# Layer normalisation at the end of a graph network layer: a small product formed on GpSimd, and another split of the scaling between ScalarE and VectorE

## The chip, the cores and the metric

The kernel runs on one core of a Trainium2 chip. The metric is the device time of one execution in microseconds (us), as the median of several runs. PE is TensorE (PEld its weight loads), DVE is VectorE, ACT is ScalarE, POOL is GpSimd, and SP is SyncE, which here only issues DMAs; "SPq" in a profile is SP's instruction queue.

## The reference

One layer of a graph network on 12,500 nodes of 128 features and 212,500 edges, then a residual sum and a layer normalisation without gain or shift:

```python
e = relu(bn(edge_attr @ ee_w1 + ee_b1, ee_g1, ee_bb1)) @ ee_w2 + ee_b2
h = h + segment_sum(e, dst)
z = h + segment_sum(h[src], dst)
z = relu(bn(z @ mlp_w1 + mlp_b1, mlp_g1, mlp_bb1))
z = relu(bn(z @ mlp_w2 + mlp_b2, mlp_g2, mlp_bb2))
out = layernorm(x + z)    # (v - mean) / sqrt(var + 1e-5), per node
```

## The kernel before, in words

Statistics of the edges, the edge network with its window sums, the node rows, the gather and sum over edges, and two dense layers with their batch statistics run one after the other, each in a block of its own. The last block, the only one that the change touches apart from one constant, is the layer normalisation. It works on 25 chunks of 512 nodes (the last has 212), with features on the partitions, and every engine runs its own program; semaphores alone tie them together. For each chunk c, with s = c modulo 8:

- SP loads the chunk of the transposed input (`load`, L1041, the DMA on L1043) into one of four buffers, and later stores the finished chunk (`store`, L1045, the DMA on L1047).
- ACT applies scale, shift and relu of the last batch normalisation (`relu`, L1116, the work on L1118).
- POOL adds the loaded input (`add_x`, L1056, the work on L1060) and counts `residual` up.
- PE turns the 512 columns into rows by four transposes into PSUM bank s (`to_rows`, L1066; they are recorded on the helper's line L629).
- DVE takes four `bn_stats` (`measure`, L1079), then four `bn_aggr` (`aggregate`, L1087), which give mean and variance of 4 x 128 nodes.
- ACT takes the square root (`root`, L1124). DVE forms the reciprocal (L1094) and then, in the small product on L1096, minus mean times reciprocal (`invert_and_shift`), and counts `ln_ready`.
- The scaling (`normalize`): four operations of 128x128 from PSUM into one of four staging buffers. ACT does it for even chunks (L1135), DVE for odd ones (L1107). It counts `normed_even` or `normed_odd`.

The order on each engine comes from `lagging` (L605): the program of an engine is a list of steps, and in turn c the k-th step is made for chunk c - k; `between` is an empty step. So DVE's turn c is: statistics of c, aggregation of c-1, reciprocal and product of c-4, scaling of c-5 if that is odd. ACT's turn c is: relu of c, root of c-4, scaling of c-7 if that is even. SP's turn c is: load c, then wait for chunk c-8 to be scaled and store it:

```python
lagging(sp, [load] + 7 * [between] + [store], BANKS)
lagging(dve, [measure, aggregate, between, between, invert_and_shift, normalize], BANKS)
lagging(act, [relu] + 3 * [between] + [root] + 2 * [between] + [normalize], BANKS)
```

SP issues in order, so the load of chunk c+9 stands behind the store of chunk c. The first eight turns are written out, turns 8 to 23 are a loop of two passes of eight turns, and the last turns are written out again.

Of the kernel before, what the change touches and what calls it, by code (L numbers as in the profile page):

```python
# [25 lines left out]
ALU = mybir.AluOpType  # L26
# [3 lines left out]
P = 128  # L30
# [31 lines left out]
PER = 4  # L62
# [23 lines left out]
def build(nc, a):  # L86
    with ExitStack() as ctx:
        def sb(name, shape, dt=F32):
            return ctx.enter_context(nc.sbuf_tensor(name, shape, dt))

        def sem(name):
            return ctx.enter_context(nc.semaphore(name))
# [79 lines left out]
        summed = sb("summed", [P, 2, CHUNK])  # L172
        quarters = summed[:, 0, 0:SPLITS * D]
        key = summed[:, 1, 0:DENSE * MIXED]
        ln = sb("ln", [P, 8 * PER * 11])
        src_dense = ln[:, 0:DENSE * MIXED].bitcast(I32)
        ln_parts = ln[:, 0:8 * PER * 6].rearrange("p (s k v) -> p s k v", s=8, k=PER)
# [21 lines left out]
        with nc.Block() as block:  # L199
# [50 lines left out]

            @block.gpsimd
            def _(pool):
                pool.memset(eps[:], EPS).then_inc(cleared, 1)
                pool.memset(ones, 1.0).then_inc(cleared, 1)
                pool.memset(wide[:], 0.0).then_inc(cleared, 1)
                pool.memset(ones_bf[:], 1.0).then_inc(cleared, 1)
                pool.memset(table[:, 0, 0:NT], 0.0).then_inc(cleared, 1)
                pool.wait_ge(base_ready, 2)
                pool.memset(table[:, 1, 0:NT], 0.0).then_inc(cleared, 1)
# [362 lines left out]
        def by_parity(c, s):  # L622

            return c + 2 - s % 2
# [340 lines left out]
        BANKS = 8  # L965

        staged_out, staged_relu = rows[:, :, 0:CHUNK], rows[:, :, CHUNK:2 * CHUNK]
        for layer in range(2):
# [64 lines left out]
        xr_in, out_done = ([sem(f"{n}{s}") for s in range(4)] for n in ("xr_in", "out"))  # L1033
        relu2, residual, turned2, ln_stat, measured, rooted, ln_ready = (
            sem(n) for n in ("relu2", "residual", "turned2", "ln_stat", "measured", "rooted", "ln_ready"))
        normed = [sem("normed_even"), sem("normed_odd")]
        ln_inverse, aggregating = sem("ln_inverse"), sem("aggregating")
        with nc.Block() as block:  # L1038
            @block.sync
            def _(sp):  # L1040
                def load(c, s, n):  # L1041
                    wait(sp, residual, c - 3)
                    sp.dma_start(stage_x[:, s % 4, 0:n], a["x_t"][:, bass.ds(c * CHUNK, n)]).then_inc(xr_in[s % 4], 16)  # L1043

                def store(c, s, n):  # L1045
                    sp.wait_ge(normed[s % 2], by_parity(c, s))
                    sp.dma_start(rows_of(a["out"], c, n), staged_out[0:n // PER, s % 4, :]).then_inc(out_done[s % 4], 16)  # L1047
                for s in range(4):
                    sp.sem_inc(out_done[s], 16)
                lagging(sp, [load] + 7 * [between] + [store], BANKS)  # L1050
                for s in range(4):
                    sp.wait_ge(out_done[s], 16 * (1 + CHUNKS // 4 + (s == 0)))

            @block.gpsimd
            def _(pool):
                def add_x(c, s, n):  # L1056
                    pool.wait_ge(relu2, c + 1)
                    pool.wait_ge(xr_in[s % 4], uses(c, s % 4, 4) + 16)
                    wait(pool, turned2, c - 1)
                    pool.tensor_tensor(summed[:, s % 2, 0:n], staged_relu[:, s % 4, 0:n], stage_x[:, s % 4, 0:n], ALU.add  # L1060
                                       ).then_inc(residual, 1)
                over_chunks(pool, add_x, slots=BANKS)

            @block.tensor
            def _(pe):
                def to_rows(c, s, n):  # L1066
                    pe.wait_ge(residual, c + 1)
                    wait(pe, normed[s % 2], by_parity(c - BANKS, s))
                    turn(pe, s, summed[:, s % 2, :], n).then_inc(turned2, 1)
                over_chunks(pe, to_rows, slots=BANKS)  # L1070

            @block.vector
            def _(dve):
                def measure(c, s, n):

                    q = n // PER
                    dve.wait_ge(turned2, c + 1)
                    for k in range(PER):
                        ins = dve.bn_stats(ln_parts[0:q, s, k, :], ps[0:q, s, k * D:(k + 1) * D])  # L1079
                    ins.then_inc(ln_stat, 1)  # L1080

                def aggregate(c, s, n):
                    q = n // PER
                    dve.wait_ge(ln_stat, c + 1)
                    dve.sem_inc(aggregating, 1)
                    for k in range(PER):
                        ins = dve.bn_aggr(ln_out[0:q, s, k, :], ln_parts[0:q, s, k, :])  # L1087
                    ins.then_inc(measured, 1)

                def invert_and_shift(c, s, n):  # L1090

                    q = n // PER
                    dve.wait_ge(rooted, c + 1)
                    dve.reciprocal(ln_rstd[0:q, s, 0, :], ln_root[0:q, s, :]).then_inc(ln_inverse, 1)  # L1094
                    dve.wait_ge(ln_inverse, c + 1)
                    dve.scalar_tensor_tensor(ln_rstd[0:q, s, 1, :], ln_out[0:q, s, :, 0], -1.0, ln_rstd[0:q, s, 0, :],  # L1096
                                             ALU.mult, ALU.mult).then_inc(ln_ready, 1)

                def normalize(c, s, n):

                    if s % 2 == 0:
                        return
                    q = n // PER
                    dve.wait_ge(ln_ready, c + 1)
                    dve.wait_ge(out_done[s % 4], uses(c, s % 4, 4) + 16)
                    for k in range(PER):
                        ins = dve.tensor_scalar(staged_out[0:q, s % 4, k * D:(k + 1) * D],  # L1107
                                                ps[0:q, s, k * D:(k + 1) * D], ln_rstd[0:q, s, 0, k:k + 1],
                                                ln_rstd[0:q, s, 1, k:k + 1], ALU.mult, ALU.add)
                    ins.then_inc(normed[1], 2)  # L1110

                lagging(dve, [measure, aggregate, between, between, invert_and_shift, normalize], BANKS)

            @block.scalar
            def _(act):
# [10 lines left out]

                def normalize(c, s, n):

                    if s % 2:
                        return  # L1130
                    q = n // PER
                    act.wait_ge(ln_ready, c + 1)
                    act.wait_ge(out_done[s % 4], uses(c, s % 4, 4) + 16)
                    for k in range(PER):
                        ins = act.activation(staged_out[0:q, s % 4, k * D:(k + 1) * D], ps[0:q, s, k * D:(k + 1) * D],  # L1135
                                             ACT.Identity, bias=ln_rstd[0:q, s, 1, k:k + 1],
                                             scale=ln_rstd[0:q, s, 0, k:k + 1])
                    ins.then_inc(normed[0], 2)
                lagging(act, [relu] + 3 * [between] + [root] + 2 * [between] + [normalize], BANKS)


# [61 lines left out]
```

## Time and profile before

| what | value |
| --- | --- |
| median of 3 runs | 2565.33 us (2565.22 to 2566.07) |
| the profiled execution, its own time | 2564.83 us |
| its span, first to last instruction | 2563.0 us |
| DVE busy over the span | 1923.8 us (75%) |
| ACT busy | 790.2 us (31%) |
| POOL busy | 1636.2 us (64%) |
| PE busy | 2310.2 us (90%) |
| granted TensorE clock, mean | 0.966 |

The shares are averages over all stages. The block that the change touches is the last 70 us; the profile's strip of 40 slices, 64 us each, shows it as its last slice, with PE at 4 tenths, DVE at 8, ACT at 6, POOL at 4, and 180 GB/s of DMA.

### The profile page before, as it was taken

Reading aid. Unit: us, or ns where it says so; the run is one execution under the profiler, and the core shown is the slowest. Engines: PE = TensorE matmul, PEld = TensorE weight load, DVE = VectorE, ACT = ScalarE, POOL = GpSimd, SP = SyncE. Lnnn points to the kernel's source line nnn. Section 1 sums busy time; section 2 is a strip of 40 time slices with the busy share of each in tenths; the row PEclk is TensorE's granted clock in tenths of the full one; section 3 lists DMA queues with packets and bytes.
Section 4 is the critical chain, followed back from the end, with each engine's and each line's share of the span. In section 5 each row is a group of like instructions: output and inputs, shape, how many; then the busy total and the mean of one; then the engine's idle time right before and its main releaser. Section 6 shows DMA issues by size and latency. Waiting matters only on the chain. (4 is left out here: it accounts for less than half of the span.)

```text
span 2563.0 us, 78164 instructions
## 1 busy us (share of the span) xinstructions
PE 2310.2 (90%) x28790; PEld 1639.5 (64%) x28790; DVE 1923.8 (75%) x2844; ACT 790.2 (31%) x1461; POOL 1636.2 (64%) x1637
## 2 busy tenths in 40 slices
PE   5699999999859999999999999999999999999874
PEld 5699999999635555555555555555555555555532
DVE  8788888888877676767767677676777767677468
ACT  0122222222342322323233232322323233232276
POOL 3144444444477777777777777777777777777504
PEclk8799999999979999999999999999999999999985
DMA  6333333333432222222222222222222222222405
GB/s 209 113 98 98 98 98 98 98 97 97 143 105 55 54 53 53 54 53 53 53 53 53 53 53 53 54 53 53 53 53 53 53 53 53 53 53 53 40 21 180
DMA packets 97213, 187.04 MB, mean 73 GB/s; under 512 B 44520, under 2 KB 46200, under 8 KB 96994
## 3 DMA queue, kind: packets, MB, share of 16 engines
q0 software_dynamic: 43008, 88.17, 13.8%
q1 hardware_dynamic: 50675, 97.48, 12.8%
q10 hardware_dynamic: 3499, 1.02, 0.2%
q8 instruction: 15, 0.25, 0.0%
q14 instruction: 16, 0.13, 0.0%
HBM read 173.73 MB, written 12.80 MB: 73 GB/s over the span
## 5 line engine op out<-in xcount | busy, mean ns | idle before, releaser
L762 POOL DMA_INDIRECT table<-h_scratch,idx x1344 | 1268.8, 944 | 414.4 <-issue 408.7
L880 DVE TENSOR_TENSOR table<-ps,keys 128x960 bf16<-128x960 f32 x840 | 937.0, 1149 | 0.5 <-PE ps L778 0.5
L790 PE MATMUL ps<-table,counts 128*32 128x384 bf16 x16800 | 745.5, 327 | 0.0
L839 ACT CAST counts<-ps 128x480 bf16<-128x480 f32 x840 | 432.1, 564 | 594.4 <-PE ps L778 577.5
L790 PEld LDWEIGHTS ps<-table,counts 128*32 128x32 bf16 x16800 | 419.7, 97 | 268.4 <-ACT counts L839 66.8
L520 POOL TENSOR_TENSOR ea_parts<-table 128x512 fp32r<-128x512 f32 x208 | 264.4, 1272 | 356.0 <-PE ps L536 289.1
L778 PE MATMUL ps<-table,low_match 128*128 128x480 bf16 x1680 | 431.1, 371 | 43.6 <-DVE table L880 27.6
L801 PEld LDWEIGHTS ps<-table 128*128 128x128 f32 x2688 | 314.6, 192 | 164.1 <-issue 126.0
L801 PE MATMUL ps<-table 128*128 128x96 f32 x2688 | 338.0, 279 | 90.2 <-DMA table<-h_scratch,idx 90.1
L551 PE MATMUL ps<-table 128*128 128x96 f32 x3328 | 414.7, 278 | 0.0
L551 PEld LDWEIGHTS ps<-table 128*128 128x128 f32 x3328 | 389.0, 192 | 0.0
L891 DVE TENSOR_TENSOR table<-table,ps 128x96 f32 x168 | 42.9, 255 | 388.6 <-PE ps L809 386.9
L778 PEld LDWEIGHTS ps<-table,low_match 128*128 128x128 bf16 x1680 | 123.5, 98 | 301.3 <-DVE table L880 123.5
L506 ACT ACTIVATE table<-table,low_rows_sb 128x512 fp32r<-128x512 f32 x208 | 149.9, 722 | 417.3 <-DMA table<-in_edges_t 371.1
L849 ACT COPY summed<-ps 128x384 f32<-128x384 f32 x168 | 80.3, 478 | 595.2 <-PE ps L790 328.6
L450 DVE TENSOR_TENSOR table<-ps,ee_negshift 128x1024 f32<-128x1024 f32 x208 | 252.7, 1215 | 6.3 <-PE ps L536 6.3
L440 DVE TENSOR_TENSOR table<-ps,rel 128x768 f32<-128x768 f32 x208 | 198.1, 952 | 8.0 <-issue 8.0
L536 PE MATMUL ps<-ee_w1parts,ea_parts 128*128 128x256 f32 x832 | 150.0, 303 | 13.2 <-POOL ea_parts L520 13.2
L858 DVE TENSOR_TENSOR table<-ps,rel 128x768 f32<-128x768 f32 x168 | 158.9, 946 | 0.0
L809 PE MATMUL ps<-gather_fold_sb,summed 128*128 128x24 f32 x1008 | 130.5, 261 | 0.7 <-ACT summed L849 0.7
L809 PEld LDWEIGHTS ps<-gather_fold_sb,summed 128*128 128x128 f32 x1008 | 126.7, 193 | 1.0 <-issue 1.0
L536 PEld LDWEIGHTS ps<-ee_w1parts,ea_parts 128*128 128x128 f32 x832 | 113.5, 191 | 13.6 <-POOL ea_parts L520 13.6
(144 smaller groups left out, 1188.8 us busy)
## 6 DMA issues: line engine op xcount, KB each, us to landing
table<-in_edges_t SPq DMA_DIRECT2D x416, 128.0 KB, 2.5
table<-h_scratch,idx POOLq DMA_INDIRECT x1344
table<-in_edges SPq DMA_DIRECT2D x26, 512.0 KB, 4.7
table<-in_x_t SPq DMA_DIRECT2D x48, 256.0 KB, 2.9
h_scratch<-table SPq DMA_DIRECT2D x24, 256.0 KB, 2.0
out<-table SPq DMA_DIRECT2D x24, 256.0 KB, 2.0
idx<-in_src_tiles SPq DMA_DIRECT2D x84, 8.0 KB, 1.7
table<-in_dst_mixed SPq DMA_DIRECT2D x1, 840.0 KB
```

What stands on the lines that cost most here:

```text
L440: dve.tensor_tensor(onehot[:, u % 2], nodes.unsqueeze(1).broadcast_to([P, GROUP_TILES, WINDOW]), rel[:, bass.ds(g * GROUP_TILES, GROUP_TIL ...
L450: dve.tensor_tensor(rows[:, u % 2, :].rearrange("p (t d) -> p t d", d=D), ps[:, b:b + 2, :].rearrange("p b (t d) -> p (b t) d", d=D), ee_n ...
L520: pool.tensor_tensor(ea_parts[:, u % 2, :], ea[:, u // 2, (u % 2) * GROUP_COLS:(u % 2 + 1) * GROUP_COLS], ea_high[:, u % 2, :].bitcast(F32 ...
L536: mm = pe.matmul(ps[:, 2 * (u % 2) + pair // 2, (pair % 2) * PAIR * D:(pair % 2 + 1) * PAIR * D], ea_parts[:, u % 2, pair * P:(pair + 1) * ...
L551: mm = pe.matmul(ps[:, 4 + 2 * (u % 2), 0:WINDOW], rows[:, u % 2, t * D:(t + 1) * D], onehot[:, u % 2, t, :], start=(t == 0), stop=(t == G ...
L762: pool.indirect_dma_start(rows[:, u, t * D:(t + 1) * D], None, h_dram, bass.IndirectOffsetOnAxis(ap=idx[:, u // 2, k:k + 1], axis=0)).then ...
L778: mm = pe.matmul(ps[:, LIST_BANKS[k], 0:LIST_COLS], low_match[:, u % 2, t, :], match[:, k, t, :], start=(t == 0), stop=(t == DENSE - 1))
L790: mm = pe.matmul(ps[32 * q:32 * q + PITCH, QUARTERS_BANK, 0:SPLITS * D], counts[:, k, b, :], h_split[:, at:at + SPLITS * D], start=(c == 0 ...
L801: mm = pe.matmul(ps[:, 4 + 2 * (u % 2), 0:WINDOW], rows[:, u, t * D:(t + 1) * D], onehot[:, u % 2, t, :], start=(t == 0), stop=(t == GROUP ...
L809: mm = pe.matmul(ps[:, 6 - 2 * (u % 2), WINDOW:WINDOW + NARROW], quarters[:, k * D:(k + 1) * D], gather_fold[:], start=(k == 0), stop=(k = ...
L839: act.copy(counts[:, k, :, 0:NARROW], ps[:, LIST_BANKS[k], 0:LIST_COLS].rearrange("p (b w) -> p b w", w=NARROW)).then_inc(list_kept, 1)
L880: dve.tensor_tensor(match[:, k], ps[:, 0, 0:LIST_COLS].unsqueeze(1).broadcast_to([P, DENSE, LIST_COLS]), keys[:, u % 2, c, :].unsqueeze(2) ...
```

## The change

A constant of four zeros is set at the start of the program. In the last block, POOL's program gets two small operations for each chunk, on 128x4 values: in turn c, after its add, `negate` forms 0 - mean of chunk c-4, and `shift` multiplies that of chunk c-6 by the reciprocal and counts `ln_ready`. DVE loses its small product. The scaling of chunks with c modulo 4 = 3 stays with DVE, one turn later than before (that of c-6 in turn c), and the three other classes are ACT's, in the same turn as before. `normed` becomes four semaphores, one for each class, and SP, PE, POOL and DVE wait on the one of the chunk's class.

```diff
+        zeros = sb("zeros", [P, PER])
...
+                pool.memset(zeros[:], 0.0)
...
-        normed = [sem("normed_even"), sem("normed_odd")]
+        normed = [sem(f"normed{k}") for k in range(4)]
+        negated = sem("negated")
+        def by_fours(c, s):
+            return c + 4 - s % 4
...
                 def store(c, s, n):
-                    sp.wait_ge(normed[s % 2], by_parity(c, s))
+                    sp.wait_ge(normed[s % 4], by_fours(c, s))
...
-                over_chunks(pool, add_x, slots=BANKS)
+                def negate(c, s, n):
+                    q = n // PER
+                    pool.wait_ge(measured, c + 1)
+                    wait(pool, normed[s % 4], by_fours(c - BANKS, s))
+                    pool.tensor_tensor(ln_rstd[0:q, s, 1, :], zeros[0:q, :], ln_out[0:q, s, :, 0], ALU.subtract
+                                       ).then_inc(negated, 1)
+                def shift(c, s, n):
+                    q = n // PER
+                    pool.wait_ge(ln_inverse, c + 1)
+                    pool.wait_ge(negated, c + 1)
+                    pool.tensor_tensor(ln_rstd[0:q, s, 1, :], ln_rstd[0:q, s, 1, :], ln_rstd[0:q, s, 0, :], ALU.mult
+                                       ).then_inc(ln_ready, 1)
+                lagging(pool, [add_x] + 3 * [between] + [negate, between, shift], BANKS)
...
                 def to_rows(c, s, n):
-                    wait(pe, normed[s % 2], by_parity(c - BANKS, s))
+                    wait(pe, normed[s % 4], by_fours(c - BANKS, s))
...
-                def invert_and_shift(c, s, n):
+                def invert(c, s, n):
                     q = n // PER
                     dve.wait_ge(rooted, c + 1)
+                    wait(dve, normed[s % 4], by_fours(c - BANKS, s))
                     dve.reciprocal(ln_rstd[0:q, s, 0, :], ln_root[0:q, s, :]).then_inc(ln_inverse, 1)
-                    dve.wait_ge(ln_inverse, c + 1)
-                    dve.scalar_tensor_tensor(ln_rstd[0:q, s, 1, :], ln_out[0:q, s, :, 0], -1.0, ln_rstd[0:q, s, 0, :],
-                                             ALU.mult, ALU.mult).then_inc(ln_ready, 1)
                 def normalize(c, s, n):
-                    if s % 2 == 0:
+                    if s % 4 < 3:
                         return
...
-                    ins.then_inc(normed[1], 2)
-                lagging(dve, [measure, aggregate, between, between, invert_and_shift, normalize], BANKS)
+                    ins.then_inc(normed[3], 4)
+                lagging(dve, [measure, aggregate, between, between, invert, between, normalize], BANKS)
...
                 def normalize(c, s, n):
-                    if s % 2:
+                    if s % 4 == 3:
                         return
...
-                    ins.then_inc(normed[0], 2)
+                    ins.then_inc(normed[s % 4], 4)
```

POOL's program in the loop of the last block, before: adds alone, each line a turn (`summed` is the sum, `table` holds both addends; the names behind "waits" are semaphores).

```order
L1060 TENSOR_TENSOR summed<-table 128x512 [waits turned2,xr_in1,relu2]
L1057 REGISTER_ALU
L1060 TENSOR_TENSOR summed<-table 128x512 [waits turned2,xr_in2,relu2]
L1057 REGISTER_ALU
L1060 TENSOR_TENSOR summed<-table 128x512 [waits turned2,xr_in3,relu2]
```

The same place now (`ln` holds means, reciprocals and products).

```order
L1068 TENSOR_TENSOR summed<-table 128x512 [waits turned2,xr_in2,relu2]
L1076 TENSOR_TENSOR ln<-zeros,ln 128x4 [waits normed2,measured]
L1084 TENSOR_TENSOR ln<-ln 128x4 [waits negated,ln_inverse]
L1065 REGISTER_ALU
L1068 TENSOR_TENSOR summed<-table 128x512 [waits turned2,xr_in3,relu2]
```

Each turn's add, which waits for a load (`xr_in`), is now followed by two small operations, and the second of them, which counts `ln_ready`, stands behind the add of a chunk six later than its own.

DVE's program in the same loop, before: a turn that ends with a scaling (L1107), here turn 8, which scales chunk 3 (`ps` is PSUM).

```order
L1079 BN_STATS ln<-ps 128x6 [waits turned2]
L1079 BN_STATS ln<-ps 128x6 x3
L1087 BN_AGGR ln<-ln 128x2 [waits ln_stat]
L1087 BN_AGGR ln<-ln 128x2 x3
L1093 REGISTER_ALU
L1094 RECIPROCAL ln<-ln 128x4 [waits rooted]
L1096 SCALAR_TENSOR_TENSOR ln<-ln 128x4 [waits ln_inverse]
L1104 REGISTER_ALU
L1105 ISA [waits ln_ready]
L1107 TENSOR_SCALAR table<-ps,ln 128x128 [waits out3]
```

The turn that scales chunk 3 now, which is turn 9.

```order
L1103 BN_STATS ln<-ps 128x6 [waits turned2]
L1103 BN_STATS ln<-ps 128x6 x3
L1111 BN_AGGR ln<-ln 128x2 [waits ln_stat]
L1111 BN_AGGR ln<-ln 128x2 x3
L1117 REGISTER_ALU
L1119 RECIPROCAL ln<-ln 128x4 [waits normed1,rooted]
L1126 REGISTER_ALU
L1127 ISA [waits ln_ready]
L1129 TENSOR_SCALAR table<-ps,ln 128x128 [waits out3]
```

The small product is gone, and the scaling stands behind the statistics of chunk 9 where it stood behind those of chunk 8.

## Rows read from the trace of the kernel before

**Rows 1.** Busy time by stretch, before the last stage and inside it (us).

```profile
core 0: us, PE busy (x) PEld busy (x) DVE busy (x) ACT busy (x) POOL busy (x), PEclk, DMA share, GB/s
0.00:2492.30 2492.30, 2282.08 (x28690) 1621.35 (x28690) 1869.74 (x2546) 746.05 (x1359) 1605.31 (x1612) 0.98 0.26 70
2513.00:2545.50 32.50, 15.76 (x56) 10.19 (x56) 30.78 (x167) 23.07 (x55) 17.70 (x14) 0.50 0.71 225
```

**Rows 2.** Who waited for whom in the last stage: total, times, longest.

```profile
PE ps L629 <- POOL summed L1060: 21.5, 18, 2.3
POOL summed L1060 <- DMA table<-in_x_t: 15.8, 14, 2.1
SPq L1047 <- DVE table L1107: 27.4, 12, 3.2
```

**Rows 3.** Two pieces of the chain that ended last: start, length, what.

```profile
2538.87 0.53 issue
2539.42 0.32 issue
```

**Rows 4.** Timeline, one round, chunk 11 to 15: start, length, engine, line, operation.

```profile
2531.68 1.37 DVE L1107 TENSOR_SCALAR table<-ps,ln 128x128 f32<-128x128 f32 x4
...
2533.23 0.35 SPq L1047 DMA_DIRECT2D out<-table  x1
2533.77 0.34 SPq L1043 DMA_DIRECT2D table<-in_x_t  x1
2536.82 1.26 POOL L1060 TENSOR_TENSOR summed<-table 128x512 f32<-128x512 f32 x1 [1.86 <-DMA table<-in_x_t]
2538.22 1.12 PE L629 MATMUL ps<-ident_sb,summed 128*128 128x128 f32 x4 [2.07 <-POOL summed L1060]
2539.74 0.88 DVE L1079 BATCH_NORM_STATS2 ln<-ps 128x6 f32<-128x128 f32 x4
2540.99 0.16 DVE L1096 SCALAR_TENSOR_TENSOR ln<-ln 128x4 f32<-128x4 f32 x1
2541.08 1.37 DVE L1107 TENSOR_SCALAR table<-ps,ln 128x128 f32<-128x128 f32 x4
```

**Rows 5.** Timeline, the same stretch: DVE's small product beside POOL's add.

```profile
2538.53 1.27 POOL L1060 TENSOR_TENSOR summed<-table 128x512 f32<-128x512 f32 x1 [0.44 <-DMA table<-in_x_t]
2538.82 1.00 DVE L1096 SCALAR_TENSOR_TENSOR ln<-ln 128x4 f32<-128x4 f32 x1
```

**Rows 6.** Timeline, start of the stage: ACT, SP, POOL and DVE.

```profile
2504.60 1.50 ACT L1135 ACTIVATE table<-ps,ln 128x128 f32<-128x128 f32 x4
...
2506.65 0.36 SPq L1047 DMA_DIRECT2D out<-table  x1
2507.30 0.35 SPq L1043 DMA_DIRECT2D table<-in_x_t  x1
...
2501.88 3.91 POOL L1060 TENSOR_TENSOR summed<-table 128x512 f32<-128x512 f32 x3
...
2510.09 1.26 POOL L1060 TENSOR_TENSOR summed<-table 128x512 f32<-128x512 f32 x1 [1.77 <-DMA table<-in_x_t]
...
2512.77 1.37 DVE L1107 TENSOR_SCALAR table<-ps,ln 128x128 f32<-128x128 f32 x4
```

**Rows 7.** Groups by line and shape: POOL's small operations, DVE's small product.

```profile
L1060 POOL TENSOR_TENSOR summed<-table 128x212 f32<-128x212 f32 x1 | 0.6, 637 | 1.2 <-PE ps L629 1.2
L255 POOL MEMSET wide<- 128x4 f32 x1 | 0.1, 103 | 0.0
...
L1096 DVE SCALAR_TENSOR_TENSOR ln<-ln 128x4 f32<-128x4 f32 x24 | 8.9, 370 | 0.8
```

**Rows 8.** Timeline, end: the last load, the last add, ACT's last scaling.

```profile
2543.18 0.34 SPq L1043 DMA_DIRECT2D table<-in_x_t  x1
...
2545.55 0.64 POOL L1060 TENSOR_TENSOR summed<-table 128x212 f32<-128x212 f32 x1 [1.22 <-PE ps L629]
...
2553.83 1.49 ACT L1135 ACTIVATE table<-ps,ln 53x128 f32<-53x128 f32 x4 [0.40 <-DVE ln L1096]
```

## The prediction

> **What bounds the kernel now.** First I asked which part of the span can move at all. The busy times by stretch [rows 1] say that all before 2492.3 us is untouched; the layer normalisation is the remaining 70.7 us. In its middle, 2513 to 2545.5, DVE is busy 30.78 of 32.5 us (95%), ACT 23.07 (71%), POOL 17.70 (54%). Read alone, that says "DVE is the bound, take work off it". The next views speak against it. The waits [rows 2] show PE waiting 18 times for POOL's add (21.5 us), POOL 14 times for the loaded input (15.8 us), and SP 12 times, 27.4 us, for DVE to finish a scaling. That closes a circle: scaling, store, load, add, transposes, DVE, scaling. SP issues in order, so load c+9 cannot leave before chunk c is scaled.
>
> One turn of that circle can be read off the timeline. Chunks are counted by SP's issues (loads 0 to 8 leave before the first store). DVE ends the scaling of chunk 11 at 2531.68 + 1.37 = 2533.05 [rows 4]. Then the store of 11 follows after 0.18 us, load 20 after 0.54 more, POOL's add of chunk 20 after 3.05, PE 1.40 after the add began, 1.12 of transposes, 0.40 until DVE takes the statistics of chunk 20, 1.34 from there to the scaling of chunk 15, and 1.37 for that. The sum is 9.40 us, the end is at 2542.45, and four chunks have gone by. From the scaling of chunk 3 (2512.77 + 1.37 = 2514.14 [rows 6]) to that of chunk 15 it is 28.31 us, three such rounds. So DVE is nearly full, but the circle sets the pace. The chain of waits names DVE for most of this stretch, yet holds "issue" pieces of 0.53 and 0.32 us just before the statistics of chunk 20 [rows 3]: DVE was held there.
>
> A second thing shows in the same rows. The small product that takes 0.16 us [rows 4] took 1.00 us at 2538.82, and ended (2539.82) with POOL's add (2538.53 + 1.27 = 2539.80) [rows 5]. Its mean is 370 ns [rows 7]. So DVE's two-input product is held by POOL's add, and the 0.40 us in the round, after PE ended at 2539.34, is that hold.
>
> **The change part by part.**
>
> The *price of a small operation on POOL* stands in no row. From below, a fill of the same 128x4 shape takes 0.10 us; from above, the add on 212 columns takes 0.64 us [rows 7]. The straight line through 212 (0.637) and 512 columns (1.27) has 2.1 ns per column and leaves 0.20 us at four; adds follow each other every 3.91 / 3 = 1.30 us [rows 6], a gap of 0.03. I take 0.25 us, so p = 0.50 us for the pair in each turn, because it is the same kind of operation as the two adds, not a fill. The bounds of p are 0.2 and 1.3. The Trainium skill, GPSIMD Engine Reference, section "Performance versus the Vector engine", speaks against this move: elementwise work takes about 1.96 times as long on GpSimd as on VectorE. By it one would be 0.16 x 1.96 = 0.31 us, an estimate, the pair 0.68 with two gaps, and the sum below +6.9 instead of +6.0 us; no row here shows it for this shape.
>
> The *new dependence* is the main term. Before, `ln_ready` of chunk c was counted by DVE in turn c+4; now POOL counts it in turn c+6, behind the add of chunk c+6. DVE's own scaling of c moves from turn c+5 to c+6. Chunk c+6 is loaded after the store of c-3, so each scaling now hangs on that of three chunks earlier, where it was four or five. The tightest circle is DVE's own, chunk 3 to 7 to 11 to 15: store 3 and load 12 (0.18 + 0.54), 3.05 until add 12, 1.26 for it, p = 0.50, 0.04 gap, then add 13, which is what the turn with the scaling of 7 needs (1.40 to PE), 1.12, no hold (the 0.40 falls away with the two-input product; if not, up to 0.40 more), 1.34, 1.37. The sum is 10.80 us where it was 9.40. An add and a pair have come into the circle (1.80), and the hold has gone (0.40).
>
> The *start*. Add 6 ended at 2504.45 (two of the three adds from 2501.88 [rows 6]). Now the `negate` of turns 4 and 5 and the pair of turn 6 come before ACT may scale chunk 0: 4 x 0.25 = 1.0, and 0.10 to start, gives 2505.55 instead of 2504.60 [rows 6], ended 2507.05. From there to add 9 it was 2510.09 - 2506.10 = 3.99, so add 9 starts at 2511.04. Then 1.40 + 1.12 + 1.34 + 1.37 to the end of the scaling of chunk 3, which now stands in turn 9: 2516.27, or 2.13 later than 2514.14.
>
> *Three rounds*: 3 x 10.80 - 28.31 = 4.09 more. Chunk 15 is scaled 6.22 us later, and load 24 and add 24 [rows 8] move with it.
>
> The *end*. From the end of add 24 (2545.55 + 0.64) to that of ACT's last scaling (2553.83 + 1.49 = 2555.32 [rows 8]) it was 9.13 us, with four scalings on ACT. Now it is a pair (0.50), five scalings (18, 20, 21, 22, 24) of 1.50 and three roots of about 0.3: 8.9. That gives back 0.2.
>
> What is taken off DVE (24 products, six of its twelve scalings) costs nothing and earns only the 0.40 above: DVE then waits for PE. ACT's six more scalings lie in waits: a round of ACT was 23.07 / 32.5 x 9.40 = 6.7 us, with one more scaling 8.2, under 10.80. The finer `normed` semaphores replace waits one for one. The fill of the zeros (0.10 us) lies at the start of the program, on an engine that idles there later.
>
> **Sum**: 2.13 + 4.09 - 0.2 = +6.0 us. The profiled execution took 2564.83 us (span 2563.0); 2570.8 on its terms. The median of the runs is 0.5 above it, so I say **2571.3 us**, 0.23% slower. Five pairs lie on the path (two in the start, three in the rounds), so the sum is 6.0 + 5 x (p - 0.5). A measurement of this kernel tells about 0.2%, here 5.1 us, from no change; my forecast lies just above that.
>
> **The rivals.**
>
> *DVE is the bound and is set free (faster).* For it: 95% busy, and a chain that names DVE. By the held products alone 8.9 - 24 x 0.16 = 5.1 us come free [rows 7]. The Trainium skill, SBUF — State Buffer, section "Who interferes with whom", has a VectorE operation with two SBUF inputs and a GpSimd operation that reads SBUF exclude each other; the trace agrees (1.00 against 0.16 us). Then ACT would pace with 8.2 us a round instead of 9.4: five rounds from 2506 to 2553 give -6.0, the start costs 0.95, 2560.3 us. It decides if load c+9 need not wait for the scaling of c. Against it: SP's 27.4 us of waiting. Chance 0.08.
>
> *The same circle, but cheap (not slower by what can be told).* If a small operation costs POOL no more than the fill, p is 0.2 and the sum +4.5; loads that no longer leave in pairs may land sooner, 2.79 us as at 2507.30 [rows 6] instead of 3.05, another 3 x 0.26. That is +3.7, 2569.0 us. It decides below p = 0.33. For it: small fills on POOL are short. Against: two inputs have to be read. Chance 0.27.
>
> *POOL is slow on small operations (slower still).* At the upper bound p = 1.3: +10.0, 2575.3 us. Chance 0.10.
>
> My forecast keeps 0.55.
>
> **How the numbers follow.** Slower by over 0.2%: 0.55 + 0.10 = 0.65; within: 0.27; faster: 0.08. The range goes from 2566.5 (the cheap circle at 2569.0, with the start's 2.13 hidden as well, rounded down) to 2576.0 (the slow POOL with the hold of 0.40 kept in two rounds). It leaves out the first rival and some of the tails.
>
> **What would show it.** Right: DVE's scalings about 10.8 us apart, four chunks each; ACT's first near 2505.5; add 24 near 2551.8; ACT's last scaling ending near 2561.3; DVE busy falling well below 95% in the middle, with waits for PE; SP's stores waiting for scalings on either engine; small operations on POOL near 0.2 us. Wrong: rounds at or under 9.4 us, add 24 at or before 2545.5, or POOL's small operations starting so late that `ln_ready` lags the add by more than 1 us.

## The result, and the profile after

The changed kernel takes 2569.12 us (median of 19 runs, 2567.48 to 2572.09) where the kernel before took 2565.32 (19 runs of the same comparison, 2563.71 to 2567.48). The ratio is 1.0015, with a 95% interval of 1.0008 to 1.0022: slower by 3.8 us, between 2.1 and 5.6. The profiled execution took 2569.83 us with a span of 2568.0, 5.0 us more than the one of before.

The stage can be cut out of either span, from ACT's first relu of it to the end. The first row is of the kernel before, the other two of the changed one (timeline, ACT).

```profile
2492.34 2.93 ACT L1118 ACTIVATE table<-table,bn_col 128x512 f32<-128x512 f32 x4 [1.35 <-PEq L971]
```

```profile
2491.66 2.93 ACT L1140 ACTIVATE table<-table,bn_col 128x512 f32<-128x512 f32 x4 [1.35 <-PEq L973]
2504.25 1.50 ACT L1157 ACTIVATE table<-ps,ln 128x128 f32<-128x128 f32 x4 [0.39 <-POOL ln L1084]
```

Before, the stage lasted 2563.0 - 2492.34 = 70.66 us; now 2568.0 - 2491.66 = 76.34. That is **5.68 us more**; the blocks before it, which the change does not touch, happened to take 0.68 less in this execution. Measured from the stage's start, ACT's first scaling begins at 12.59 us instead of 12.26.

The busy times by stretch of the changed kernel answer to [rows 1].

```profile
core 0: us, PE busy (x) PEld busy (x) DVE busy (x) ACT busy (x) POOL busy (x), PEclk, DMA share, GB/s
2492.30:2513.00 20.70, 11.28 (x40) 7.28 (x40) 11.24 (x77) 14.24 (x32) 15.30 (x22) 0.50 0.62 188
2513.00:2550.00 37.00, 15.25 (x55) 10.06 (x56) 21.14 (x140) 26.49 (x67) 20.55 (x41) 0.50 0.54 173
2550.00:2568.00 18.00, 1.64 (x7) 0.82 (x5) 5.79 (x36) 9.20 (x28) 2.60 (x13) 0.50 0.38 142
```

In the middle DVE is now busy 21.14 of 37.0 us (57%, it was 95%), ACT 26.49 (72%), POOL 20.55 (56%). No engine is near full, and yet the stage is longer. The waits answer to [rows 2].

```profile
PE ps L631 <- POOL summed L1068: 29.0, 20, 4.7
DVE ln L1103 <- PE ps L631: 22.1, 15, 4.6
ACT table L1157 <- POOL ln L1084: 13.4, 12, 3.1
...
SPq L1055 <- ACT table L1157: 23.1, 14, 4.0
SPq L1055 <- DVE table L1129: 14.4, 5, 3.5
```

PE's waits for POOL's add grew from 21.5 to 29.0 us; DVE now waits 22.1 us for PE; ACT waits 13.4 us for the product on POOL; SP's stores wait for scalings on both engines. Everything waits round the circle. DVE's scalings of chunks 3, 7, 11 and 15 show its pace (timeline, DVE).

```profile
2513.47 1.34 DVE L1129 TENSOR_SCALAR table<-ps,ln 128x128 f32<-128x128 f32 x4
2524.71 1.34 DVE L1129 TENSOR_SCALAR table<-ps,ln 128x128 f32<-128x128 f32 x4
...
2536.32 1.34 DVE L1129 TENSOR_SCALAR table<-ps,ln 128x128 f32<-128x128 f32 x4
2547.60 1.34 DVE L1129 TENSOR_SCALAR table<-ps,ln 128x128 f32<-128x128 f32 x4
```

The rounds are 11.24, 11.61 and 11.28 us, 34.13 together, where the three of before took 28.31 [rows 4, 6]. The first round in SP's and POOL's rows: stores 3, 4, 5 and loads 12, 13, 14 alternate, then the adds of chunks 12 and 13.

```profile
2514.99 0.35 SPq L1055 DMA_DIRECT2D out<-table  x1
2515.54 0.34 SPq L1051 DMA_DIRECT2D table<-in_x_t  x1
2516.08 0.35 SPq L1055 DMA_DIRECT2D out<-table  x1
2516.62 0.34 SPq L1051 DMA_DIRECT2D table<-in_x_t  x1
2517.35 0.86 SPq L1055 DMA_DIRECT2D out<-table  x1
2518.40 0.34 SPq L1051 DMA_DIRECT2D table<-in_x_t  x1
...
2519.56 1.26 POOL L1068 TENSOR_TENSOR summed<-table 128x512 f32<-128x512 f32 x1 [4.24 <-DMA table<-in_x_t]
2521.07 1.26 POOL L1068 TENSOR_TENSOR summed<-table 128x512 f32<-128x512 f32 x1
```

Scaling 3 ends at 2514.81, and its store, which was waiting, lets three stores and three loads go within 3.8 us. POOL's add of chunk 12 starts 4.02 us after load 12 was issued, and waits for that load. POOL's small operations, with the adds of chunks 17 and 18 around them (timeline, POOL):

```profile
2532.69 1.27 POOL L1068 TENSOR_TENSOR summed<-table 128x512 f32<-128x512 f32 x1 [0.90 <-issue]
2533.91 0.20 POOL L1076 TENSOR_TENSOR ln<-zeros,ln 128x4 f32<-128x4 f32 x1
2534.06 0.20 POOL L1084 TENSOR_TENSOR ln<-ln 128x4 f32<-128x4 f32 x1
2534.21 1.27 POOL L1068 TENSOR_TENSOR summed<-table 128x512 f32<-128x512 f32 x1
```

One takes 0.20 us, but they start 0.15 us apart, and the next add starts 1.52 us after the one before it, 0.22 later than without them (1.30 [rows 6]).

### The profile page after: what moved, and what is told of

The parts are those of the page before. It is cut to its first block and busy times, and to the rows that moved or that the text cites. A ratio compares the mean times of both kernels' runs of the same rounds, so it can differ in the third digit from the quotient of the medians.

```text
span 2568.0 us, 78265 instructions
## 1 busy us (share of the span) xinstructions
PE 2309.1 (90%) x28790; PEld 1638.5 (64%) x28790; DVE 1907.7 (74%) x2795; ACT 796.7 (31%) x1485; POOL 1644.6 (64%) x1688
## 3 DMA queue, kind: packets, MB, share of 16 engines
q1 hardware_dynamic: 50675, 97.48, 12.5%
```

## The experiments

A round is four chunks, between DVE's scalings of chunks 3, 7, 11 and 15. "Stage" is counted as above, in the one profiled execution of each kernel; the stage began between 2488.75 and 2496.24 us in the fourteen traces, though no edit touches the blocks before it, so the stage and its rounds are read beside the medians. The ratios are those of all runs to runs of the kernel before in the same comparison, whose median was 2564.3 to 2564.9 us for the experiments.

| kernel | median us | ratio to before, 95% interval | three rounds, us | stage, us |
| --- | --- | --- | --- | --- |
| before | 2565.32 | 1 | 28.31 | 70.66 |
| changed | 2569.12 | 1.0015 (1.0008 to 1.0022) | 34.13 | 76.34 |
| split_undone | 2567.58 | 1.0013 (1.0004 to 1.0022) | 32.45 | 74.66 |
| product_on_dve | 2561.43 | 0.9987 (0.9978 to 0.9996) | 27.43 | 67.19 |
| small_ops_first | 2561.87 | 0.9985 (0.9976 to 0.9994) | 27.66 | 68.69 |
| stores_later | 2557.75 | 0.9972 (0.9962 to 0.9983) | 25.62 | 64.72 |
| after_sp_written_out | 2566.20 | 1.0007 (0.9997 to 1.0016) | 30.22 | 71.53 |
| before_stores_later | 2565.95 | 1.0006 (0.9997 to 1.0015) | 30.21 | 72.78 |
| split_undone_stores_later | 2556.55 | 0.9969 (0.9958 to 0.9980) | 24.26 | 63.48 |
| after_half_stores | 2564.91 | 1.0002 (0.9993 to 1.0011) | 32.14 | 71.45 |
| before_no_hold | 2567.99 | 1.0014 (1.0005 to 1.0023) | 29.33 | 74.53 |
| before_no_hold_stores_later | 2567.99 | 1.0010 (1.0001 to 1.0019) | 28.71 | 73.85 |
| product_on_dve_stores_later | 2558.85 | 0.9980 (0.9971 to 0.9989) | 25.59 | 65.76 |
| before_sp_written_out | 2563.77 | 0.9993 (0.9984 to 1.0002) | 28.76 | 70.45 |

The theory was that of the prediction: what costs is the circle of scaling, store, the load queued behind it, add and scaling, which the change closed over three chunks instead of four or five. The main rival was that the added operations cost by themselves.

### One part undone at a time

**split_undone**: the changed kernel with half and half again.

```diff
-                    if s % 4 < 3:
+                    if s % 2 == 0:
...
-                    if s % 4 == 3:
+                    if s % 2:
```

> The changed kernel with the split undone: ACT and DVE scale every second chunk again, the product stays on POOL, DVE's scaling stays one turn later than before. Theory of the circle (scaling, store, the load behind it on SP, add, scaling; what costs is that a scaling hangs on the one of three chunks earlier): nothing in the circle changes, so DVE's scalings of chunks 3, 7, 11, 15 stay 10.6 to 11.6 us apart and the time stays at 2568 to 2571 us. Rival (work: the extra operations on ACT and POOL cost by themselves): ACT has its old six scalings less, about half of the loss goes, 2566 to 2567.5 us, rounds near 10.

The loss stays: 2567.58 us, ratio 1.0013 against 1.0015, rounds of 10.68, 11.18 and 10.59. The time lies between the interval that the theory gave and the rival's, the rounds (mean 10.82) are in the theory's. Six scalings less on ACT bought 1.7 us of the stage and 0.02% by the ratios, whose intervals overlap, so the work on ACT is not what costs most.

**product_on_dve**: the changed kernel with the product and its order on DVE as before, and the new split kept.

```diff
-                lagging(pool, [add_x] + 3 * [between] + [negate, between, shift], BANKS)
+                over_chunks(pool, add_x, slots=BANKS)
...
+                    dve.wait_ge(ln_inverse, c + 1)
+                    dve.scalar_tensor_tensor(ln_rstd[0:q, s, 1, :], ln_out[0:q, s, :, 0], -1.0, ln_rstd[0:q, s, 0, :],
+                                             ALU.mult, ALU.mult).then_inc(ln_ready, 1)
...
-                lagging(dve, [measure, aggregate, between, between, invert, between, normalize], BANKS)
+                lagging(dve, [measure, aggregate, between, between, invert, normalize], BANKS)
```

> The changed kernel with the small product back on DVE in its old place, DVE's scaling back one turn earlier, and the new split (ACT three of four) kept. Theory of the circle: a scaling hangs on that of four or five chunks earlier again, rounds 9.0 to 9.6 us, time 2563.5 to 2566 us, no slower than before by 0.1%. Rival (work): ACT's six extra scalings of 1.5 us stay, about half of the loss stays, 2567 to 2568 us.

2561.43 us, faster than the kernel before (ratio 0.9987) and 2 us below the theory's interval; rounds of 8.91, 9.50, 9.02. So the split alone is a small gain, and the whole loss lies in the product's way through POOL, with DVE's later turn that goes with it: by its work or by its place.

**small_ops_first** tells work from place: the same operations on the same engines, but in each of POOL's turns the two small ones stand ahead of the add, and DVE scales a turn earlier.

```diff
-                lagging(pool, [add_x] + 3 * [between] + [negate, between, shift], BANKS)
+                def leading(engine, stages, slots):
+                    def step_of(c, s, n):
+                        for k, stage in reversed(list(enumerate(stages))):
+                            if not (isinstance(c, int) and c < k):
+                                stage(c - k, (s - k) % slots, n if k == 0 else CHUNK)
...
+                leading(pool, [add_x] + 3 * [between] + [negate, between, shift], BANKS)
...
-                lagging(dve, [measure, aggregate, between, between, invert, between, normalize], BANKS)
+                lagging(dve, [measure, aggregate, between, between, invert, normalize], BANKS)
```

> The changed kernel with the order within POOL's turn turned round (shift of c-6, negate of c-4, then the add of c) and DVE's scaling one turn earlier, as it was before the change. All work stays on the engines where the change put it. Theory of the circle: the product of chunk c no longer waits for load c+6, a scaling hangs on that of four chunks earlier, rounds about 9.0 us (9.4 before, without the 0.4 of DVE's held product), time 2562.5 to 2565.5 us. Rival (work): same operations on the same engines, so as the changed kernel, 2568 to 2570 us, rounds near 11.4. Rival (loads in bunches of three are slow by themselves): rounds fall only if loads leave one by one, 10 to 10.5, 2566 us.

2561.87 us, 0.6 below the theory's interval; rounds of 8.78, 10.01, 8.87 (mean 9.22) instead of 11.4. With all the work left on the engines where the change put it, order alone turns a loss of 0.15% into a gain of 0.15% (ratio 0.9985). The rival of the work is out. So is the rival of the bunches: three loads still leave close together (loads 12, 13 and 14 within 2.94 us, where it was 2.86), and the rounds are shorter all the same.

### The circle taken away

**stores_later**: SP's program written out, the store of chunk c behind the load of c+11.

```diff
-                lagging(sp, [load] + 7 * [between] + [store], BANKS)
+                for c in range(CHUNKS + 1 + 11):
+                    if c <= CHUNKS:
+                        load(c, c % BANKS, TAIL if c == CHUNKS else CHUNK)
+                    if c >= 11:
+                        store(c - 11, (c - 11) % BANKS, TAIL if c - 11 == CHUNKS else CHUNK)
```

> The changed kernel with SP's program written out and the store of chunk c behind the load of c+11 instead of c+8, so that loads run up to the four buffers ahead and do not wait for scalings of three chunks earlier. Theory of the circle: rounds fall to the next limit, ACT's 8.2 us, or up to 9.0 with waits; time 2560 to 2565 us. Rival (work): 2568 to 2570 us, unchanged. Rival (transfers): loads and stores then overlap all the time, and rounds stay at 10 or more, 2566 to 2568 us.

2557.75 us, 2.3 below the theory's interval, rounds of 8.54, 8.53, 8.55, within it. The stretch 2513 to 2539 (columns as in the busy times above), and who POOL then waits for:

```profile
2513.00:2539.00 26.00, 13.91 (x50) 9.12 (x51) 18.65 (x123) 23.57 (x61) 19.10 (x39) 0.50 0.80 240
```

```profile
POOL summed L1072 <- ACT table L1144: 5.1, 8, 0.7
```

ACT is busy 23.57 of 26 us (91%) and POOL's adds wait 8 times for its relu, and no longer for loads: the next limit looks like ACT, as forecast.

**after_sp_written_out** is the control: the same program with 8 in place of 11.

> Control: the changed kernel with SP's program written out as in stores_later, but the store of chunk c still behind the load of c+8. Theory of the circle: the place of the store in SP's order is what counted, so rounds of 10.8 to 11.6 us and 2567 to 2570 us, as the changed kernel. Rival (what helped was the loop taken off SP): near 2558 us, rounds near 8.5.

2566.20 us, rounds of 10.13, 10.07, 10.02: of the 8.5 us that stores_later took off the three rounds, writing out gave 3.9 and the later store 4.6. The theory's interval was missed, on the short side, and the rival's by far. The loads 12, 13 and 14 of this kernel (timeline, SP) leave in another pattern:

```profile
2516.20 0.42 SPq L1051 DMA_DIRECT2D table<-in_x_t  x1
2517.17 0.43 SPq L1051 DMA_DIRECT2D table<-in_x_t  x1
2519.97 0.43 SPq L1051 DMA_DIRECT2D table<-in_x_t  x1
```

Load 12 follows its store by 0.39 us (store 3 at 2515.81) and not 0.55, and load 14 leaves 2.80 us after load 13, where it left 1.78 us after it: there is no bunch of three. By the profile's time from issue to landing the three took 3.1, 3.4 and 2.9 us, and in the changed kernel 3.9, 4.1 and 3.6.

**before_stores_later**: the same edit, with 11, on the kernel before.

> The kernel before with the store of chunk c behind the load of c+11. Theory of the circle: the circle no longer binds and DVE does, with its work of about 7.9 us a round and the held products on top: rounds of 8.3 to 8.9 us, 2558.5 to 2562 us, so between stores_later's 2557.75 and the kernel before; the change is then worth something, 1 to 3 us, where it cost 4. Rival (DVE's work already bound the kernel before): rounds stay at 9.3 to 9.4, 2564 to 2566 us.

Here the theory fell. 2565.95 us is in the rival's interval, and the rounds of 9.98, 10.25, 9.98 are longer than either gave: with the circle gone, nothing is won. The stretch 2513 to 2539, PE's waits for DVE's scaling (total, times, longest), two pairs of POOL's adds, and DVE's small products beside them, one and by group:

```profile
2513.00:2539.00 26.00, 11.20 (x41) 7.38 (x42) 25.60 (x124) 18.12 (x43) 12.43 (x10) 0.50 0.66 201
```

```profile
PE ps L629 <- DVE table L1111: 11.3, 8, 1.7
```

```profile
2524.75 2.48 POOL L1064 TENSOR_TENSOR summed<-table 128x512 f32<-128x512 f32 x2 [2.71 <-PE ps L629]
2529.67 2.49 POOL L1064 TENSOR_TENSOR summed<-table 128x512 f32<-128x512 f32 x2 [2.43 <-ACT table L1122]
...
2526.00 1.25 DVE L1100 SCALAR_TENSOR_TENSOR ln<-ln 128x4 f32<-128x4 f32 x1
2529.70 1.25 DVE L1100 SCALAR_TENSOR_TENSOR ln<-ln 128x4 f32<-128x4 f32 x1
```

```profile
L1100 DVE SCALAR_TENSOR_TENSOR ln<-ln 128x4 f32<-128x4 f32 x24 | 12.5, 520 | 0.8
```

DVE is busy 25.60 of 26 us (98%), holds included, and PE now waits for DVE's scalings to free its PSUM banks. The adds come two at a time. The product that starts at 2526.00, with the second add of its pair, runs until 2527.25, the end of that add (2524.75 + 2.48 = 2527.23). The one that starts at 2529.70, with the first add of its pair, ends at 2530.95, when half of the pair is done (2529.67 + 2.49 = 2532.16). So a hold lasts one add at the most, also beside two in a row, and each pair holds one product; but the held products now start close to the start of an add and wait for nearly all of it. The mean rose from 370 ns [rows 7] to 520, 12.5 us in all. Earlier adds are bought with longer holds; that these alone make the round longer than 9.4 us was not tested.

**split_undone_stores_later**: the product on POOL, the scaling half and half, the stores later.

> The product on POOL, the scaling half and half, the store of chunk c behind the load of c+11. In stores_later ACT's work (8.2 us a round) is the limit; here ACT has 6.7 and DVE about 7.6. Theory: rounds of 7.7 to 8.3 us, time 2554 to 2557.5 us, the fastest of all. Rival (transfers limit below 8.5): rounds stay near 8.5, 2557 to 2559 us.

2556.55 us, rounds of 8.12, 8.03 and 8.11, both as the theory gave: the fastest of all, and below both kernels. It differs from before_stores_later by the product's engine, by DVE's scaling a turn later and by the semaphores of the classes, and the medians are 9.4 us apart. So with the scaling half and half, moving the product off DVE, with the later scaling that goes with it, is worth much once the loads do not wait for it.

**before_sp_written_out**: the control on the other side, with 8.

> Control on the other side: the kernel before with SP's program written out and the store of chunk c still behind the load of c+8. In the changed kernel writing it out took rounds from 11.4 to 10.05 us, by shorter issues and loads that no longer left in threes. Here loads already leave in pairs and DVE stands at 9.4 with its held products: theory 9.2 to 9.6 us a round, 2563 to 2565.5 us, so that of the two changes in before_stores_later neither helps. Rival (the circle alone binds the kernel before, and its issues shorten by 0.15 to 0.3 us a round and the loop's 0.5 us goes): rounds of 9.0 to 9.15, 2562 to 2563 us.

2563.77 us, ratio 0.9993 with 1 inside the interval, rounds of 8.98, 10.66, 9.12, on average 9.59. By the times, writing SP's program out gives the kernel before nothing that can be told. But two of the three rounds are the rival's (9.0 to 9.15), and the middle one holds a load that no theory had: load 14, on the path there (chain of waits).

```profile
2518.65 4.26 DMA table<-in_x_t
```

It landed 4.3 us after its issue, and load 15 after 4.5, though they left as a pair behind two stores as the others did, which landed after 3.0 to 3.6. Why, no run shows. So this control leaves open whether the circle alone sets the pace of the kernel before.

### The hold and the transfers

**before_no_hold**: the kernel before with the product as four operations that take one column each, the reciprocal as a per-partition factor. **before_no_hold_stores_later**: the same with the stores later.

```diff
-                    dve.scalar_tensor_tensor(ln_rstd[0:q, s, 1, :], ln_out[0:q, s, :, 0], -1.0, ln_rstd[0:q, s, 0, :],
-                                             ALU.mult, ALU.mult).then_inc(ln_ready, 1)
+                    for k in range(PER):
+                        ins = dve.tensor_scalar(ln_rstd[0:q, s, 1, k:k + 1], ln_out[0:q, s, k, 0:1], ln_rstd[0:q, s, 0, k:k + 1],
+                                                -1.0, ALU.mult, ALU.mult)
+                    ins.then_inc(ln_ready, 1)
```

> The kernel before with DVE's product of 128x4 formed by four operations on one column each, with one input in SBUF and the reciprocal as the per-partition factor, so that POOL's add should not hold them. Theory that the circle and DVE (work plus held products, mean 370 ns) both stood near 9.4 us a round: the hold of 0.4 us falls out of the circle, four small operations add 0.1 to 0.2, rounds 9.1 to 9.3, 2563 to 2565 us. Rival (the hold alone bound the kernel before): rounds of 8.4 to 8.8, 2559 to 2561 us. If the small operations are still held, their mean is over 0.3 us and nothing is gained.

> The same with the store of chunk c behind the load of c+11: neither the circle nor the hold. Theory: before_stores_later gained nothing (2565.95 us) because POOL's adds then came in pairs and held both products of a pair (mean 520 ns); without the hold DVE's own work of 8.0 to 8.8 us a round is left, 2557 to 2561 us. Rival (DVE's work without any hold is what bound before_stores_later): rounds stay at 9.8 to 10.2, 2564 to 2566 us.

Both 2567.99 us, rounds of 9.55, 10.22, 9.56 and of 9.55, 9.60, 9.56. Both theories missed, because the substitute was priced wrongly. From the four small operations to the scaling behind them (before_no_hold, timeline, DVE):

```profile
2521.56 0.58 DVE L1097 TENSOR_SCALAR ln<-ln 128x1 f32<-128x1 f32 x4
2522.05 1.36 DVE L1109 TENSOR_SCALAR table<-ps,ln 128x128 f32<-128x128 f32 x4
```

The four run in 0.58 us each time, never longer, so the hold is gone; but they occupy DVE for 0.49 us and not the 0.1 to 0.2 that I expected. DVE's work alone is then 4 x (0.80 + 0.28 + 0.18 + 0.49) + 2 x 1.27 = 9.5 us a round, which is what is measured in all but one round (10.22). What DVE without hold and without the dearer product would have given was not measured.

**product_on_dve_stores_later**: the new split, the product on DVE as one operation, the stores later.

> The new split with the product on DVE as one operation, and the store of chunk c behind the load of c+11. Theory: DVE has 6.5 us of work a round and up to four holds of up to 1.1 us, ACT 8.2; rounds of 8.5 to 9.3 us, 2558 to 2562 us, slower than stores_later (2557.75 us, rounds of 8.54), which differs by the product's engine alone. Rival (where loads run free the product's engine does not matter): 2557 to 2558 us, rounds 8.5, in ACT's limit.

2558.85 us, rounds of 8.50, 8.60 and 8.49. The rounds are those of stores_later, the medians differ by 1.1 us and the intervals of the two ratios overlap: undecided. The stretch 2513 to 2539 and the product's group tell that it stands at an edge:

```profile
2513.00:2539.00 26.00, 13.85 (x51) 9.14 (x51) 25.59 (x135) 24.53 (x62) 15.46 (x13) 0.50 0.79 237
```

```profile
L1110 DVE SCALAR_TENSOR_TENSOR ln<-ln 128x4 f32<-128x4 f32 x24 | 12.4, 518 | 0.8
```

DVE is busy 25.59 of 26 us and ACT 24.53: with held products of 518 ns both are nearly full, and the round is no longer than in stores_later.

**after_half_stores**: the changed kernel storing columns 0 to 255 of each row group; it leaves half of the output out.

```diff
-                    sp.dma_start(rows_of(a["out"], c, n), staged_out[0:n // PER, s % 4, :]).then_inc(out_done[s % 4], 16)
+                    sp.dma_start(rows_of(a["out"], c, n)[:, 0:CHUNK // 2], staged_out[0:n // PER, s % 4, 0:CHUNK // 2]).then_inc(out_done[s % 4], 16)
```

> The changed kernel storing only half of each finished row group (columns 0 to 255 of 512; half of the output is left out), the order of all issues as it is. Theory that loads which leave in bunches of three with three stores land later by sharing the transfer engines: the loads of 4.0 to 4.5 us land in 3.2 to 3.8, rounds fall from 11.4 to 10.6 to 11.0, 2565.5 to 2568 us. Rival (the long rounds come from waits between engines, not from transfers): loads first in a bunch stay as late, rounds 11.2 to 11.6, 2568 to 2570 us.

Rounds of 10.39, 11.08, 10.67 (mean 10.71), inside the first theory's 10.6 to 11.0; the time of 2564.91 us is below its interval: from the scaling of chunk 15 to the end it is 17.41 us where it was 20.40, which the theory had left out. Loads 12 and 13 and their adds:

```profile
2512.72 0.34 SPq L1051 DMA_DIRECT2D table<-in_x_t  x1
2513.80 0.34 SPq L1051 DMA_DIRECT2D table<-in_x_t  x1
...
2515.64 1.26 POOL L1068 TENSOR_TENSOR summed<-table 128x512 f32<-128x512 f32 x1 [1.48 <-DMA table<-in_x_t]
2517.41 1.26 POOL L1068 TENSOR_TENSOR summed<-table 128x512 f32<-128x512 f32 x1 [0.20 <-issue]
```

Load 13's time from issue to landing, in the changed kernel and here:

```profile
DMA to landing us min/median/max: 4.1/4.1/4.1
DMA to landing us min/median/max: 3.5/3.5/3.5
```

Load 12 landed after 2.9 us where it took 3.9. Add 13 started 3.61 us after its load's issue and not 4.45, but the 4.45 was not the load's: in the changed kernel POOL was still at add 12 and its pair when load 13 had landed. These two loads and their stores leave as they did, but load 14 leaves 2.60 us after load 13 and not 1.78. In the second round all six issues stand within 0.13 us of where they stood, and loads 16, 17 and 18 landed after 2.6, 3.4 and 3.5 us where it was 2.8, 3.9 and 3.7. So part of the long rounds, about 0.7 of 11.4 us, goes with the bytes of the stores beside the loads.

## Why the prediction was right, and where it was off

The direction, the mechanism and the range held: 2571.3 forecast, 2569.12 measured, in 2566.5 to 2576.0. The rise is 0.15%, so by the bound of 0.2% the case that came true is "within", which had 0.27; 0.65 stood on "slower by more". In the profile the sum was nearer, 6.0 forecast for a stage that took 5.68 more, but three of its terms were off, by 0.75 too much, 1.73 too little and 1.32 too little given back, and the errors cancelled: that the two numbers lie so close is luck.

- **The bound.** "DVE is nearly full, but the circle sets the pace" was half of it. The runs fit a kernel before that stands against two limits at once, near 9.4 us a round: the circle, and DVE with its held products. For the circle speak the two rounds of 8.98 and 9.12 in before_sp_written_out; for DVE, that before_stores_later gained nothing with the circle open, at 98% busy. This reading is argued: the later stores lengthened the holds too, and no run opens the circle of the kernel before without longer holds or dearer work on DVE. The rival "DVE is the bound and is set free" named the point from which it decides, that load c+9 need not wait for the scaling of c: where the store stands later, it came true (stores_later, 8.54 us a round where 8.2 was given for ACT).
- **The new dependence.** Right, and shown by small_ops_first (order alone undoes the loss), and by stores_later against after_sp_written_out.
- **The price of the pair.** 0.50 us was taken. The operations do take 0.20 us each, as the line through the two adds gave, but they overlap: the pair holds up the next add by 0.22, and the product is ready 0.30 after the add (2534.26 after 2533.96). The Trainium skill's factor of 1.96 (GPSIMD Engine Reference, "Performance versus the Vector engine") is measured there on an add of 2048 columns, and does not carry over to four: here it is 0.20 against 0.16 us for the two engines' small operations, a factor of 1.3.
- **The start.** 2.13 us forecast, 1.38 measured: from the stage's start, the scaling of chunk 3 begins at 2513.47 - 2491.66 = 21.81 us, where it was 2512.77 - 2492.34 = 20.43. The cheaper pair accounts for most: ACT's first scaling is 0.33 late instead of 0.95.
- **The three rounds.** 4.09 us more forecast, 5.82 measured. The step that failed is "3.05 until add 12", a load's time taken from a round where loads leave in pairs. First round, measured and forecast: store 0.18 and 0.18, load 0.55 and 0.54, until add 12 4.02 and 3.05, until add 13 1.51 and 1.80, until the scaling of 7 3.64 and 3.86, scaling 1.34 and 1.37; 11.24 and 10.80. In the later rounds the first load of the bunch takes 2.9, but the second 4.04 and 4.51 (landed after 3.9 and 4.4, where the second of a pair landed after 3.4 to 3.6 before), and holds add 17 and add 21, 2.47 and 2.67 us behind the add before them where 1.80 was forecast. And load 16 leaves 1.06 us after its store, where SP's loop turns, and not 0.54; it did so before the change too. The second rival had it that loads would no longer leave in pairs and might land sooner; they left in threes, because DVE's scaling is late and those of the next two chunks on ACT end close to it (chunks 3, 4 and 5 at 2514.81, 2514.90 and 2517.19).
- **The hold** fell away as said: PE ends chunk 19 at 2539.35 in the changed kernel, and DVE starts its statistics at 2539.39.
- **The end.** 0.2 us back was forecast, 1.52 came back. The last add and ACT's last scalings (changed kernel, timeline):

```profile
2552.05 0.63 POOL L1068 TENSOR_TENSOR summed<-table 128x212 f32<-128x212 f32 x1 [2.38 <-issue]
...
2556.98 4.26 ACT L1157 ACTIVATE table<-ps,ln 128x128 f32<-128x128 f32 x12
```

From the last add's end (2552.68) to the last scaling's (2561.24) it is 8.56 us, where it was 9.13 [rows 8] and 8.9 was forecast: the profile shows no wait among the last twelve operations. From there to the end of the span it is 6.76 instead of 7.68; that part was not in the sum, and its cause is open.

Sum of the stage: 1.38 + 5.82 - 1.52 = 5.68 us. The medians of all runs lie only 3.8 apart: the two profiled executions lie on opposite sides of their medians (0.5 below, 0.7 above). The blocks before the stage vary by more than that between traces; whether the stage varies too is open. Of the rivals, "the same circle, but cheap" came nearest, at 2569.0 us and a pair under 0.33; its quicker loads did not come.

## What to carry to other kernels

Before work is moved off the engine that looks full, find the circle through queues that are served in order (here a load behind a store behind a wait), and count over how many tiles it closes with the new waits: a lag of one more turn cost more than the freed engine gave, and the same work with the small operations ahead of the long one in each turn gained. Where two limits stand near the same height, removing one may show nothing: with the scaling half and half, the product on GpSimd and the later store together gave 2556.55 us, where the product on GpSimd alone gave 2567.58 and the later store alone 2565.95. A transfer's time read from a trace belongs to the pattern in which its transfers leave, a change of waits changes the pattern, and single loads strayed by over 1 us within one pattern.

## What the runs showed of the hardware

- GpSimd's operations of 128x4 in this kernel last 0.20 us each and start 0.15 us apart.
- DVE's product with two inputs in SBUF is held for the rest of the add that POOL is at: 0.16 us alone, 1.00 beside an add that had begun 0.29 us earlier [rows 5], 1.25 where both begin together, and no longer than that beside two adds in a row (before_stores_later). The Trainium skill, SBUF — State Buffer, section "Who interferes with whom", says that such an operation and a GpSimd operation that reads SBUF exclude each other; the runs agree, and in the form with one tensor input and a per-partition factor (before_no_hold) no hold shows: 0.58 us for four, beside an add or not.
- In the three rounds of the kernel before, a load of 256 KB landed 2.7 to 3.1 us after its issue as the first of a pair, and after 3.4 to 3.6 as the second; in the changed kernel's bunches of three loads and three stores the second took 3.9 to 4.4. With half of the stores' bytes the second took 3.4 to 3.8. Bunches are not the only cause: a pair in before_sp_written_out took 4.3 and 4.5.
- SP's issues stand 0.39 us apart from store to load in a written-out program and 0.55 us in the loop.
